# Loading stage: one queue for all transfers, masks and statistics reordered, loops written out

## The edit

SyncE issues all transfers of the stage: adjacency tiles 0 to 3, then the weights, the attention vectors and x, then tiles 4 to 15, each once its buffer is free. ScalarE issues none. The loops of SyncE, TensorE and ScalarE are written out, and the semaphore increments that stood for "buffer free" at the start are gone: the first tiles have no such wait. ScalarE's load of the table of its square root moves from the stage's end to its start. VectorE's statistics of x stand in two halves, eight rows of tiles ahead of masks 12 and 13 and eight ahead of masks 14 and 15, instead of at the end. The division of the 8-bit masks (even tiles ScalarE, odd tiles VectorE) stays.

```diff
--- before.py
+++ after.py
@@ -162,17 +162,20 @@
         bb_ok, m_ok, tp_ok, mt_ok = sem("mask_tile"), sem("mask_kept"), sem("mask_turned"), sem("mask_T_kept")
         wp, m_odd = sem("weight_prep"), sem("mask_kept_odd")
         dg = sem("diagonal")
-        gate, gate_sp = sem("act_gate"), sem("sync_gate")
+        gate = sem("act_gate")
 
         def load_sync(sp):
-            with sp.Fori(0, T // 4) as i:
-                for b in range(4):
-                    sp.wait_ge(bb_ok, i * 4 + b + 1)
-                    sp.sem_inc(gate_sp, 1)
-                    if b % 2 == 1:
-                        sp.wait_ge(m_odd, i * 2 + b // 2 + 1)
-                        sp.sem_inc(gate_sp, 1)
-                    sp.dma_start(adjb[b], adj_t[:, bass.ds(i * 4 + b, 1), :]).then_inc(adj_ld[b], 16)
+            def tile(n):
+                sp.dma_start(adjb[n % 4], adj_t[:, n:n + 1, :]).then_inc(adj_ld[n % 4], 16)
+
+            for n in range(4):
+                tile(n)
+            load_weights(sp)
+            for n in range(4, T):
+                sp.wait_ge(bb_ok, n - 3)
+                if n % 2:
+                    sp.wait_ge(m_odd, (n - 4) // 2 + 1)
+                tile(n)
 
         def load_weights(eng):
             for i, w in enumerate(weights):
@@ -203,31 +206,24 @@
 
         def load_tensor(pe):
             pe.wait_ge(consts_ok, 3)
-            pe.sem_inc(tp_ok, 2)
-            with pe.Fori(0, T // 2) as i:
-                for b in range(2):
-                    pe.wait_ge(bb_ok, i * 2 + b + 5)
-                    pe.wait_ge(mt_ok, i * 2 + b + 1)
-                    for j in range(T):
-                        last = pe.transpose(tp(b, BF16)[:, P * j:P * j + P], bb[b][:, P * j:P * j + P], ident[:])
-                    last.then_inc(tp_ok, 1)
+            for n in range(T):
+                pe.wait_ge(bb_ok, n + 1)
+                if n >= 2:
+                    pe.wait_ge(mt_ok, n - 1)
+                for j in range(T):
+                    last = pe.transpose(tp(n % 2, BF16)[:, P * j:P * j + P], bb[n % 2][:, P * j:P * j + P], ident[:])
+                last.then_inc(tp_ok, 1)
 
         def load_scalar(act):
-            load_weights(act)
-            act.sem_inc(mt_ok, 2)
-            act.sem_inc(m_ok, 1)
-            with act.Fori(0, T // 4) as i:
-                for b in range(4):
-                    if b % 2 == 0:
-                        act.wait_ge(bb_ok, i * 4 + b + 5)
-                        act.sem_inc(gate, 1)
-                        act.activation(no_edge[:, bass.ds(i * 4 + b, 1), :].rearrange("p a j -> p (a j)"), bb[0],
-                                       ACT.Copy).then_inc(m_ok, 1)
-                    act.wait_ge(tp_ok, i * 4 + b + 3)
-                    act.sem_inc(gate, 1)
-                    act.activation(no_edge_T[:, :, bass.ds(i * 512 + b * P, P)],
-                                   tp(b % 2, BF16).rearrange("p (j i) -> p j i", j=T), ACT.Copy, scale=NEG
-                                   ).then_inc(mt_ok, 1)
+            act.wait_ge(consts_ok, 1)
+            sqrt_table(act)
+            for n in range(T):
+                if n % 2 == 0:
+                    act.wait_ge(bb_ok, n + 1)
+                    act.activation(no_edge[:, n], bb[0], ACT.Copy).then_inc(m_ok, 1)
+                act.wait_ge(tp_ok, n + 1)
+                act.activation(no_edge_T[:, :, P * n:P * n + P], tp(n % 2, BF16).rearrange("p (j i) -> p j i", j=T),
+                               ACT.Copy, scale=NEG).then_inc(mt_ok, 1)
 
         def load_vector(dve):
             count = [0]
@@ -237,18 +233,16 @@
                 ins.then_inc(wp, 1)
                 dve.wait_ge(wp, count[0])
 
-            dve.sem_inc(bb_ok, 4)
-            dve.sem_inc(m_odd, 2)
-
             def mask_tiles(first, last):
 
                 for n in range(first, last):
-                    i, b = n // 4, n % 4
-                    dve.wait_ge(adj_ld[b], i * 16 + 16)
-                    dve.wait_ge(tp_ok, n + 1)
-                    if b % 2 == 0:
-                        dve.wait_ge(m_ok, i * 2 + b // 2 + 1)
-                    else:
+                    b = n % 4
+                    dve.wait_ge(adj_ld[b], 16 * (n // 4 + 1))
+                    if n >= 2:
+                        dve.wait_ge(tp_ok, n - 1)
+                    if n >= 2 and n % 2 == 0:
+                        dve.wait_ge(m_ok, n // 2)
+                    if n % 2:
                         dve.tensor_scalar(no_edge[:, n], adjb[b], 0, None, ALU.is_le).then_inc(m_odd, 1)
                     dve.tensor_scalar(bb[b % 2], adjb[b], 0, None, ALU.is_le).then_inc(bb_ok, 1)
             mask_tiles(0, 4)
@@ -293,18 +287,20 @@
             split_weights(((W0, ws0), (WNB, ws1[:, :, :, 0:D])))
             mask_tiles(10, 12)
             split_weights(((WLINE, ws1[:, :, :, D:]), (W2, ws2[:, :, :, 0:D])))
+            dve.wait_ge(x_ld, 16)
+            for t in range(T // 2):
+                row_stats(dve, fronts[0], t)
             mask_tiles(12, 14)
             split_weights(((WQ, wsq), (WK, wsk), (WV, wsv)))
             step(dve.tensor_scalar(ws2[:, 0, :, D:], w12[:], wup[:, WS:WS + 1], None, ALU.mult))
             step(dve.scalar_tensor_tensor(ws2[:, 1, :, D:], w12[:], wup[:, WS:WS + 1], ws2[:, 0, :, D:],
                                           ALU.mult, ALU.subtract))
+            for t in range(T // 2, T):
+                row_stats(dve, fronts[0], t)
             mask_tiles(14, 16)
-            dve.wait_ge(bb_ok, T + 4)
+            dve.wait_ge(bb_ok, T)
             step(dve.memset(G[:, :, 0, D:], 1.0))
             step(dve.memset(G[:, :, 1, D:], 0.0))
-            dve.wait_ge(x_ld, 16)
-            for t in range(T):
-                row_stats(dve, fronts[0], t)
             dve.wait_ge(consts_ok, 6 + 4)
 
         def set_diagonal_aside(dve):
@@ -1648,7 +1644,7 @@
             return dict(pool=fronts[i].pool, vector=fronts[i].vector, scalar=fronts[i].scalar, tensor=fronts[i].tensor)
 
         stages = [
-            dict(sync=load_sync, pool=load_pool, vector=load_vector, scalar=lambda e: (load_scalar(e), sqrt_table(e)),
+            dict(sync=load_sync, pool=load_pool, vector=load_vector, scalar=load_scalar,
                  tensor=load_tensor),
             front_stage(0),
             dict(pool=l0_unit_pool, vector=l0_unit_vector, scalar=l0_unit_scalar, tensor=l0_unit_tensor),
```

## What the kernel has to compute

```python
h = jnp.maximum(_layernorm(x, axis=-1), 0.0)
x = x + _L0_gnn_ref(h, adj, L0_gnn_W)          # cosine similarity, softmax over (adj > 0) | eye
h = jnp.maximum(_layernorm(x, axis=-1), 0.0)
x = x + _L1_gnn_ref(h, adj, ...)               # mean of the first 64 neighbours, two linears
h = jnp.maximum(_layernorm(x, axis=-1), 0.0)
x = x + _L2_gnn_ref(adj, h, ...)               # additive attention, elu
h = jnp.maximum(_layernorm(x, axis=-1), 0.0)
x = x + _L3_gnn_ref(h, adj, ...)               # 8 heads, where(adj > 0, 0, -inf), hard maximum
return x
```

## Where the time went without the edit

| | |
|---|---|
| time, median of 3 runs | 1052.0 us (1049.96 to 1052.96) |
| the profiled execution's own time | 1053.52 us |
| its span | 1051.8 us |
| busy over the span: PE, DVE, ACT, POOL | 83%, 76%, 66%, 19% |
| end of VectorE's last statistic in the loading stage | 73.35 us |
| DVE busy in 20 to 70 us, in the ten 5 us windows | 3.85 to 4.89 us each |
| DMA share in 5 to 15, 15 to 20, 20 to 55 us | 1.00, 0.78, 0.96 to 1.03 |
| total busy in 0 to 80 us, DVE and ACT | 55.56 us, 53.46 us |

### Its profile

How to read it: one execution, slowest core, us unless ns; L and a number is a source line. 1 busy time by engine, 2 the same in 40 slices (tenths; PEclk the granted TensorE clock), 3 DMA queues, 4 the chain that set the end, 5 groups by cost and what they waited for, 6 DMA issues and landing times. The chain is left out here.

```text
span 1051.8 us, 22317 instructions
## 1 busy us (share of the span) xinstructions
PE 874.0 (83%) x8352; PEld 593.6 (56%) x8352; DVE 798.5 (76%) x1448; ACT 694.2 (66%) x870; POOL 199.9 (19%) x303
## 2 busy tenths in 40 slices
PE   2547999999788977619898996877999999999996
PEld 2435666666545655514454554532677677677665
DVE  3977678888845566678785757558999999999991
ACT  3966667667540101416674767536999999999995
POOL 1015000000046990400220100210111121121121
PEclk9968999999989999757996989886999999999999
DMA  8910000000000000000000000496000000000000
GB/s 338 414 46 1 1 1 1 1 0 1 1 11 1 1 1 1 2 0 1 1 1 1 1 1 1 155 275 140 5 19 10 10 20 10 10 20 10 11 22 12
DMA packets 24927, 40.95 MB, mean 39 GB/s; under 512 B 2080, under 2 KB 21792, under 8 KB 22816
## 3 DMA queue, kind: packets, MB, share of 16 engines
q1 hardware_dynamic: 20272, 35.92, 10.7%
q10 hardware_dynamic: 4592, 4.20, 1.2%
HBM read 31.72 MB, written 8.39 MB: 38 GB/s over the span
## 5 line engine op out<-in xcount | busy, mean ns | idle before, releaser
L1546 ACT ACTIVATE arena<-arena,row_min 128x2048 fp8e4<-128x2048 f32 x128 | 258.0, 2016 | 15.0 <-DVE row_min L1522 15.0
L1462 PE MATMUL psum<-arena 128*128 128x512 f16 x512 | 157.6, 394 | 26.1 <-DVE row_min L1522 15.6
L1522 DVE CUSTOM_DVE_ANT_0 arena<-psum,arena 128x1024 f32<-128x1024 f32 x128 | 156.3, 1224 | 20.4 <-ACT arena L1546 10.3
L1522 DVE CUSTOM_DVE_ANT_0 arena<-psum,arena,row_min 128x1024 f32<-128x1024 f32 x128 | 162.4, 1279 | 0.3 <-PE psum L1462 0.3
L1475 PEld LDWEIGHTS psum<-byte_bit,arena 128*128 128x128 fp8e4 x2048 | 123.9, 98 | 44.4 <-issue 25.1
L1475 PE MATMUL psum<-byte_bit,arena 128*128 128x128 bf16 x2048 | 136.6, 220 | 7.7 <-ACT arena L1554 7.6
L619 PE MATMUL psum<-arena 128*128 128x512 f16 (+1 forms) x384 | 92.9, 379 | 1.0 <-POOLq L146 1.0
L1485 PEld LDWEIGHTS psum<-arena 128*128 128x128 fp8e4 x2048 | 76.3, 98 | 21.5 <-issue 0.9
L380 POOL TENSOR_SCALAR arena<-arena,cols 128x256 f32<-128x256 f32 x56 | 30.8, 571 | 297.8 <-DVE cols L358 297.8
L1554 ACT ACTIVATE arena<-psum 128x512 int32<-128x512 f32 x128 | 77.8, 608 | 13.8 <-PE psum L1475 12.8
L1485 PE MATMUL psum<-arena 128*128 128x64 f16 x2048 | 81.1, 193 | 0.8 <-issue 0.8
(11 more groups left out here) (228 smaller groups left out, 1699.8 us busy)
## 6 DMA issues: line engine op xcount, KB each, us to landing
arena<-adj SPq DMA_DIRECT2D x16, 1024.0 KB, 8.5
qk_rows<-arena SPq DMA_DIRECT2D x16, 256.0 KB, 4.3
arena<-qk_rows SPq DMA_DIRECT2D x12, 256.0 KB, 5.6
arena<-qk_rows SPq DMA_DIRECT2D x4, 768.0 KB, 13.1
arena<-x ACTq DMA_DIRECT2D x1, 2048.0 KB, 31.0
x_save<-arena SPq DMA_DIRECT2D x1, 2048.0 KB, 7.3
arena<-qk_rows SPq DMA_DIRECT2D x16, 128.0 KB, 5.2
arena<-x_save SPq DMA_DIRECT2D x16, 128.0 KB, 2.0
```

Of the source, the lines that this page charges most:

```text
L1462: last = pe.matmul(psum[:, 2 * buf + c, :], q4[:, h, bass.ds(n * P, P)], k4[:, h, HB * q + CH * c:HB * q + CH * c + CH], start=True, stop= ...
L1522: dve.tensor_tensor_reduce(ms[h % 4][:, q], psum[:, 2 * buf:2 * buf + 2, :].rearrange("p a b -> p (a b)"), m3[par][:, HB * q:HB * q + HB], ...
L1546: act.activation(picks[:, h].rearrange("p (a b) -> p a b", a=2), ms[h % 4], ACT.Sign, bias=row_min[:, 1, h:h + 1], scale=-1.0, saturate=Fa ...
```

## On the chip

Slower: a run takes 0.72% more time than it did.

| | before | after |
|---|---|---|
| time, median of 20 runs each | 1052.1 us (1041.39 to 1056.38) | 1057.45 us (1054.5 to 1064.55) |
| ratio, 95% interval | | 1.0072 (1.0049 to 1.0095) |
| profiled execution's own time, span | 1053.52 us, 1051.8 us | 1059.74 us, 1058.0 us |
| last mask of the loading stage ends (VectorE) | 64.45 us | 73.74 us |
| VectorE's first instruction of the next stage | 73.56 us | 77.66 us |

The changed kernel is slower: 5.35 us between the medians, and the interval excludes no change. The medians alone make a ratio of 1.0051. The ratio in the table is that of the means, 1057.85 and 1050.31 us. It is larger because 5 of the 20 runs of the kernel before took only 1041.39 to 1046.19 us, and no run of the changed kernel took less than 1054.5. The loading stage gives 77.66 - 73.56 = 4.1 us in the trace.

A forecast was written before the change was run, and what follows sets the result against it. The prediction took VectorE as the loading stage's bound: a 1 us gain from the early start, then 4.1 us of turning and copy exposed behind its end, made the stage +3 us and the time 1055.0 us, range 1050.5 to 1059.0.

The forecast's parts named there:

- Main cause: End of loading stage: last tile's turning and ScalarE's copy follow VectorE's end, no longer hidden under statistics; stage +3 us.
- The tail's size: Behind the last mask: turning and ScalarE's copy take 4.1 us, from 64.45 to 68.54 us in the kernel before.
- The early start is lost at tile 4: Loading stage: tile 4, behind weights and x, lands at 26 to 27.5 us; VectorE ends near 72.5, gaining 1 us.
- Tile 5's wait: VectorE in the loading stage: tile 5 lands 2.5 us behind tile 4, a wait of another 1 us.
- the estimate: Single queue up to tile 4: 9.44 MB, 5.44 moved by 16 us, the missing 4.0 MB taking 10 to 11.5 us.
- Sum: Whole loading stage: ends near 76.5 us instead of 73.4, +3 us.
- The other side: Queue order not kept: tile 4 near 20 us, stage ends at 70, 1048.5 us; faster by over 0.3% had chance 0.1.

## Afterwards

### Why the prediction was right in its direction and too small

The prediction was 1055.0 us, 3 us over the kernel before, within a range of 1050.5 to 1059.0. Measured were 1057.45 us, 5.35 us over it (ratio 1.0072, 1.0049 to 1.0095).

**Main cause: right.** The prediction said that the turning and the copy of the last tile would follow VectorE's end instead of hiding under the statistics. That is what costs most. The statistics of x moved ahead of the last four masks, so that nothing of VectorE is left to run beside the turning and ScalarE's copy of the last tile. The kernel before with this one move took 1057.55 us against 1051.53, and its loading stage ended 5.2 us later, of which 1.5 us are the load and use of the square root's table, which the changed kernel has at the stage's start; the changed kernel with the statistics back at the end took 1053.29 us, its stage 3.0 us shorter. Eight of the sixteen rows of tiles behind the last mask were enough to bring the stage's end back (74.59 us, against 74.70 with all sixteen): what the stage pays for is the uncovered tail, not the place of the statistics as such.

**The tail's size: right.** 4.1 us were predicted, from the last mask's end at 64.45 us to the copy's end at 68.54 us. The changed kernel has the last mask's end at 73.74 us and the copy's at 77.60: 3.9 us. Of these, 0.3 us run beside two short instructions that VectorE still has behind the last mask (it ends at 74.05), so 3.55 us are uncovered. Where the table load of the square root was left at ScalarE's end, the tail was 5.7 us; the change moves it to the start and so saves 1.5 us there, a part that the prediction passed over. The Trainium skill, "ScalarE: Activation LUTs", section "Table sets: the hidden batching unit", says that cheap functions such as copy are in every table set. The trace agrees: with the square root's table loaded first and the loop written out, ScalarE loaded one table in the stage instead of five, at 1283 ns each, and ran all its copies on it.

**The early start is lost at tile 4: right in mechanism, mis-sized.** This is the step that failed. The prediction had tile 4 landing at 26 to 27.5 us, another 1 us of waiting for tile 5, and VectorE ending the stage at 72.5 us, 0.85 us earlier than before. Tile 5's wait was as it said, 1.15 us. But tile 4's mask started at 28.28 us, 1.5 us behind the middle of the range, and VectorE ended at 74.05 us (its last instruction starts at 73.98), 0.7 us later than before: a gain of 0.85 us was forecast and a loss of 0.7 us measured.

Of the 9.44 MB up to tile 4 the estimate had 5.44 moved by 16 us, and took the missing 4.0 MB at 336 to 414 GB/s without a break (by these rates they take 9.7 to 11.9 us, where it said 10 to 11.5). There was a break, and it wasn't new: from 18 to 20 us the engines of the kernel before moved 93 GB/s, and those of the changed kernel 118. The next rows are the GB/s of both, kernel before first, in slices of 2 us from 0 to 80 us; 18 to 20 us is the tenth.

```profile
GB/s 6 314 365 428 394 417 428 371 374 93 335 425 429 431 406 429 427 414 428 421 429 423 427 426 373 356 389 315 20 0 0 0 0 0 0 0 0 4 0 0
GB/s 45 274 406 434 401 438 366 384 375 118 378 388 429 446 410 442 414 442 406 438 406 446 381 406 365 283 418 352 8 0 0 0 8 0 0 0 0 0 0 0
```

The windows of the changed kernel show the same (the last two columns are DMA share and GB/s):

```profile
15.00:18.00 3.00, 1.89 (x16) 1.62 (x16) 0.94 (x1) 3.00 (x3) 0.00 (x0) 1.00 1.09 378
18.00:20.00 2.00, 0.00 (x0) 0.00 (x0) 0.00 (x0) 1.79 (x1) 0.00 (x0) 1.00 0.45 118
20.00:25.00 5.00, 0.00 (x0) 0.00 (x0) 3.89 (x1) 0.00 (x0) 0.00 (x0) 1.00 1.10 393
```

For 2 us the engines moved 118 GB/s instead of about 390, which is (390 - 118) x 2 / 390 = 1.4 us of transfer, about what tile 4 was late. The DMA share of 0.78 in 15 to 20 us of the kernel before was its sign, and the prediction put this term at nothing. The single queue didn't cause the lull, and late issues don't tell the two kernels apart: the sixth weight did hold SyncE's sequencer for 5.74 us, yet x was issued at 15.97 us in the changed kernel and at 15.69 in the one before. ScalarE's sequencer in the kernel before:

```profile
15.69 0.46 ACTq L186 DMA_DIRECT2D arena<-x  x1
```

SyncE's in the changed kernel:

```profile
5.53 5.74 SPq L182 DMA_DIRECT2D arena<-wk_T  x1
...
15.97 0.43 SPq L189 DMA_DIRECT2D arena<-x  x1
16.45 22.50 SPq L169 DMA_DIRECT2D arena<-adj  x8
```

In both kernels the lull begins 2 to 2.5 us behind the issue of the last of the five smallest transfers (`we` and `be`, 0.1 and 0.5 KB each). In the changed kernel with the weights and x issued by ScalarE again, the last of them was issued 4 us later, and the lull came at 22.4 to 24.8 us, with 92 to 154 GB/s. It came at 18 to 20 us too with x moved out from behind them (126 GB/s). That the lull goes with these small transfers is argued from this, not tested. That x's place in the queue is what holds tile 4 was tested: with x behind tile 11 the mask of tile 4 started at 24.30 us, neither tile 4 nor 5 was waited for, and the next stage began at 72.36 us instead of 77.66.

**Sum.** Predicted: stage end near 76.5 us, +3. In the trace the next stage starts at 77.66 us, +4.1: VectorE ends 0.7 us later and the rest of the tail, to the next stage, adds 3.4. Undoing only the statistics' move gives nearly the same division, 3.0 and 1.1 us (74.70 against 73.56 us with the statistics back at the end); there tile 4's mask started 0.3 us later than in the changed kernel.

**What stays open.** The medians differ by 5.35 us and the stage by 4.1, which is below the interval's lower end of 0.49%, 5.2 us. The prediction put what follows the loading stage at no change. In the profiled executions that part took 978.2 us before and 980.3 us after, with the same work in it, but these two executions were 1.4 and 2.3 us above the medians of their kernels. The six other kernels, none of which changes that part either, took 976.8 to 979.3 us there and once 985.4, and the kernel with only half of the statistics back took 3.6 us more than the kernel before for a stage 1.0 us longer. No run here separates a real effect on later stages from this spread. Written-out loops can't be shown as its source: the kernel before, loops kept, with the statistics moved, was 6.0 us slower for a stage 5.2 us longer, and the kernel with loops written out, statistics at the end and x later was 3.1 us faster for a stage 3.1 us shorter.

**The other side.** The prediction's strongest case for a faster kernel was tile 4 landing near 20 us beside weights and x. The single queue kept its order instead: tile 4 came behind x, and its mask began at 28.28 us.

### What to carry to other kernels

Work that can run at any time, such as these statistics, belongs behind the last item of a chain through several engines, where it covers the chain's tail: with half of the statistics put back, 4.3 us of them covered the 3.9 us of the tail, and ahead of the last item they covered nothing. A head start on one engine is worth only what the next transfer in the queue allows, so look up what stands between the first tiles and the next before counting the gain, and put what is needed last (x, first used at 54 us) late in the queue.

### What the runs showed of the hardware

- Taking a start gate away can slow another queue. With the first masks freed and the weights in ScalarE's queue, its issues lasted until 20.5 us instead of 16.15 us, while more adjacency tiles could be issued beside them; the third mask waited 12.72 us, and the kernel took 1060.3 us. The Trainium skill, "DMA: Bandwidth & Descriptors", section "Queues, rings and completion order", says that each DMA engine takes turns between the queues that have work for it. The trace agrees as far as it shows this: in the first 32 us both queues held the engines, with 56.6% and 35.0% of their time; the turns themselves aren't in it. That the tiles held the issues is argued, not tested.
- Issuing isn't free for the engine that does it. One issue took 0.43 to 0.49 us at its shortest, and 3.1 to 5.7 us at its longest, while earlier transfers of its queue were under way. In the kernel before, ScalarE's issues lasted to 16.15 us, and VectorE's first mask waited for them until 16.41; on SyncE such a long issue delays only the issues behind it.
